# Two one-head attention levels: the softmax sum taken ahead of the scores, its log put into the shift, products over half the image; GpSimd's filter taps in one run

### Which function is being tuned?

```python
def _L2_conv_ref(x, Wq, bq, Wk, bk, Wv, bv, alpha):      # "level 2"
    q = einsum('mc,bcn->bmn', Wq, xf) + bq                # MID = 16 rows
    k = einsum('mc,bcn->bmn', Wk, xf) + bk
    v = einsum('oc,bcn->bon', Wv, xf) + bv
    wmat = softmax(einsum('bmi,bmj->bij', q, k), axis=-1)
    y = einsum('bcj,bij->bci', v, wmat)
    return alpha[0] * y + x
def _L3_conv_ref(x, ...):                                 # "level 3"
    xs = bn_relu(conv2d(x, w_sam, 1), ...)
    xs = sam(xs, w_qk, w_v, gamma_sam)     # one-head attention, scale 1/sqrt(16), plus xs
    xc = bn_relu(conv2d(x, w_cam, 1), ...)
    xc = cam(xc, gamma_cam)                # softmax of the channels' Gram matrix, plus xc
    return conv2d(concatenate([xs, xc], axis=1), w_out, 1)
```

### Which lines change?

The two levels get a new scheme. After `max1` and its maximum, ScalarE takes the exponential of those first scores in place in PSUM with the sum per query (`es1`), then the logarithm of the sums of a half's chunks (`ln1`); VectorE subtracts it from the negated maximum (`sh1`), in a rounded and a remainder part, TensorE turns both into two rows (`row1`), VectorE copies them under the queries, and the second scores' exponential (`st1`) comes out normalised. `st1` and `pv1` work on halves of 256 and 320 queries in place of chunks of 128; `pv1` has the values as the stationary operand, so that its result has channels on partitions: no column of ones, no division, no transposes back. The residual is added once per half. Level 2's values are moved out of PSUM by VectorE in place of ScalarE. GpSimd runs the low parts of the second filter straight behind its middle taps, ahead of its inputs of the first image, and the wait for VectorE's last low part is gone. The image's parts are rows 12 to 24, then 0 to 12, in place of 0 to 13, then 13 to 24. The filler products are three ahead of one `st1` of level 2, and none in level 3.

```diff
-FILL = {"load": 9, "max": 1, "stats": 6, "hn": 8, "row1": {(3, 0): 2},
-        "st1": {(2, 0): 2, (2, 1): 2, (3, 0): 2}}
+FILL = {"load": 9, "max": 1, "stats": 6, "hn": 8, "st1": {(2, 0, 0): 3}}
+LATE_CHUNKS = [(0, 1), (2, 3, 4)]
+RESIDUAL = {(1, 1): (11, H), (0, 2): (0, 11), (0, 1): (0, 10), (1, 2): (10, H)}
+PARTS = [(12, H), (0, 12)]
+LATE = """
+max1 2 0 D, max1 2 4 C, max1 2 1 A, es1 2 0, es1 2 4, max1 2 2 B, max1 2 3 D, es1 2 1, ln1 2 0, es1 2 3,
+es1 2 2, vT1 2 0 C, vT1 2 1 C, sh1 2 0, vc1 2, ln1 2 1, row1 2 0 A, st1 2 0 0 D, sh1 2 1, st1 2 0 2 C,
+row1 2 1 B, st1 2 0 1 A, pv1 2 0 1 D, st1 2 1 0 B, st1 2 1 1 C, pv1 2 0 4 D, pv1 2 0 0 D, st1 2 1 2 A,
+pv1 2 1 1 D, pv1 2 1 2 D, pv1 2 1 0 D, pv1 2 1 3 D, pv1 2 1 4 D, pv1 2 0 3 D, pv1 2 0 2 D, conv 0 42, qk 3 0 A,
+conv 0 12, conv 1 8, qk 3 1 B, vT1 3 0 D, conv 1 10, max1 3 0 A, es1 3 0, max1 3 1 B, es1 3 1, vT1 3 1 D, ws1,
+max1 3 3 A, ln1 3 0, conv 1 4, sh1 3 0, max1 3 2 D, conv 1 5, es1 3 3, max1 3 4 B, es1 3 2, row1 3 0 A,
+es1 3 4, conv 1 9, st1 3 0 0 D, ln1 3 1, st1 3 0 1 A, sh1 3 1, pv1 3 0 1 D, pv1 3 0 0 D, row1 3 1 A,
+st1 3 0 2 B, pv1 3 0 2 D, pv1 3 0 3 D, st1 3 1 2 A, st1 3 1 1 B, pv1 3 0 4 D, pv1 3 1 4 D, relu1, st1 3 1 0 A,
+pv1 3 1 3 D, pv1 3 1 2 D, ycT B, pv1 3 1 1 D, pv1 3 1 0 D, gram B, conv 2 12, PcT B, conv 2 6, cam_out B,
+conv 2 54
+"""
...
@@ GpSimd
             wino_middle(1)
+            wino_lows(1)
             wino_inputs(0)
-            pool.wait_ge(wino_in_lo[0][WINO[-1]], 1)
-            wino_lows(1)
             wino_middle(2)
@@ ScalarE
+            s.preload_act_table_set("natural_log_exp_and_others")
...
+            def sums1(n, c):
+                rows = CHUNKS[c][1]
+                t = wait_full(act, ("max1", n, c))
+                act.wait_ge(nrm1_ready[n], of_level("max1", n).index(("max1", n, c)) + 1)
+                s.activation(t.ap[0:rows, :, 0:NH], t.ap[0:rows, :, 0:NH], ACT.Exp, bias=nrm1[0:rows, c:c + 1],
+                             accum_out=sum1[0:rows, c:c + 1])                    .then_inc(sum1_ready[n] if c in (last_sum(n, 0), last_sum(n, 1)) else t.drained, 1)
+            def logs1(n, g):
...
+                s.activation(log, sum1[:, of], ACT.Ln).then_inc(log1_ready[n], 1)
+            def exps1(n, g, i):
+                of = key_pair(i)
+                rows = CHUNKS[of[-1]][1]
+                t = wait_full(act, ("st1", n, g, i))
+                cols = query_half(g)
+                s.activation(probs1[0:rows, of[0]:of[-1] + 1, cols], t.ap[0:rows, 0:len(of), 0:cols.stop - cols.start],
+                             ACT.Exp).then_inc(t.drained, 1)
@@ VectorE
-            def normalise1(n, c):
-                rows = CHUNKS[c][1]
-                t = wait_full(dve, ("pv1", n), c + 1)
-                link(v.reciprocal(rec1[0:rows, c:c + 1], pv_tile(n, c)[:, C:C + 1]))
-                v.tensor_scalar(attT[0:rows, c, :], pv_tile(n, c)[:, 0:C], rec1[0:rows, c:c + 1], None, ALU.mult)\
-                    .then_inc(t.drained, 1)
+            def shifts1(n, g):
+
+                dve.wait_ge(nrm1_ready[n], max(of_level("max1", n).index(("max1", n, c)) for c in LATE_CHUNKS[g]) + 1)
+                dve.wait_ge(log1_ready[n], of_level("ln1", n).index(("ln1", n, g)) + 1)
+                of, log, shift = small_columns(n, g)
+                v.tensor_tensor(shift1_rows[:, of, 0], nrm1[:, of], log, ALU.subtract).then_inc(shift1_ready[n], 1)
+                link(v.tensor_tensor(shift, nrm1[:, of], log, ALU.subtract))
+                dve.wait_ge(shift1_ready[n], of_level("sh1", n).index(("sh1", n, g)) + 1)
+                v.tensor_tensor(shift1_rows[:, of, 1], shift, shift1_rows[:, of, 0].bitcast(F32), ALU.subtract)                    .then_inc(uses["max1", n, last_sum(n, g)].drained, 1)
+            def row1(n, g):
+                t = wait_full(dve, ("row1", n, g))
+                cols = query_half(g)
+                v.tensor_copy(q_stack1[SZ1:SL1, cols], t.ap[0:2, 0, 0:cols.stop - cols.start]).then_inc(t.drained, 1)
@@ TensorE
-                for j in range(NC):
-                    ins = mm(pv_tile(n, c), probs1[:, j, at:at + wide], vT1[:, j, :], start=j == 0, stop=j == NC - 1)
-                ins.then_inc(uses["pv1", n].full, 1)
-
-            def transposed(n, c):
-                at, rows = CHUNKS[c]
-                wait_drained(pe, ("pv1", n), c + 1)
-                t = take(pe, ("yT", n))
-                nc.tensor.transpose(y_cols(n, at, at + rows), attT[0:rows, c, :], w("ident")[0:rows, 0:rows])\
-                    .then_inc(t.full, 1)
+            def scores1(n, g, i):
+                cols = query_half(g)
+                t = take(pe, ("st1", n, g, i))
+                warm(t.ap[:, 0], FILL["st1"].get((n, g, i), 0))
+                wait_drained(pe, ("row1", n, g))
+                wait_drained(pe, ("qk", n, 1))
+                for j in key_pair(i):
+                    k_at, rows = CHUNKS[j]
+                    ins = one(t.ap[0:rows, j % 2, 0:cols.stop - cols.start], k_stack1[0:SL1, k_at:k_at + rows],
+                              q_stack1[0:SL1, cols])
+                ins.then_inc(t.full, 1)
+            def weighted1(n, g, j):
...
+                wait_drained(pe, ("st1", n, g, j // 2))
+                cols, products = query_half(g), of_level("pv1", n, g)
+                ins = mm(y_cols(n, cols.start, cols.stop), vT1[:, j, :], probs1[:, j, cols],
+                         start=products[0] == ("pv1", n, g, j), stop=products[-1] == ("pv1", n, g, j))
+                if products[-1] == ("pv1", n, g, j):
+                    ins.then_inc(t.full, 1)
```

More of the change, by code:

```diff
@@ L149, in _whole_use @@
     return {"pv": ("acc", *step[1:2]), "den": ("acc", *step[1:2]), "vT": ("vT",)}.get(step[0], step)
-def _late_order():
[L156 to L169, removed]
@@ new lines @@
+max1 3 3 A, ln1 3 0, conv 1 4, sh1 3 0, max1 3 2 D, conv 1 5, es1 3 3, max1 3 4 B, es1 3 2, row1 3 0 A,
[4 more added lines that the diff above has]
+"""
+def _late_order():
+    steps, pairs = [], {}
+    for words in (item.split() for item in LATE.split(",")):
+        step = (words[0], *(int(word) for word in words[1:] if word.isdigit()))
+        steps.append(step)
+        if words[-1] in "ABCD":
+            pairs[_late_use(step)] = words[-1]
+    return steps, pairs
@@ L172, in _plan, with _late_use @@
+def _late_use(step):
+    return step[:2] if step[0] in ("vT1", "pv1") else step
 def _plan():
@@ L184, in _plan @@
             begun.add(use)
-    counts = {"qk": (1, 1), "vT1": (1, 2), "max1": (1, 1), "row1": (2, 3), "pv1": (NC, NC), "yT": (NC, len(RESIDUAL)),
+    counts = {"qk": (1, 1), "vT1": (1, 2), "max1": (1, 1), "row1": (1, 1), "st1": (1, 1), "pv1": (2, 2),
               "ycT": (1, 2), "gram": (1, 1), "PcT": (1, 1), "cam_out": (2, 2)}
[L189 to L194, removed]
+    steps, pairs = _late_order()
+    for s in steps:
+        use = s[:2] if s[0] == "conv" else _late_use(s)
+        if use in begun or s[0] != "conv" and use not in pairs:
             continue
@@ L203, in _plan @@
         else:
-            in_turn = s[0] in ("max1", "row1") and s[1] == 2
-            plan.append((use, next(turns) if in_turn else pairs.get(use) or pairs[s[0]], *counts[s[0]]))
+            plan.append((use, pairs[use], *counts[s[0]]))
     return plan
@@ L313, in program @@
         k_stack1 = sb("k_stack1", [N], F32R)
-        vT1 = sb("vT1", [NC, C + 1])
-        nrm1 = sb("nrm1", [NC], F32R)
-        rec1 = sb("rec1", [NC])
+        vT1 = sb("vT1", [NC, C])
+        nrm1, sum1 = (sb(n, [NC]) for n in ("nrm1", "sum1"))
+        shift1_rows = sb("shift1_rows", [NC, 2], F32R)
+        lo_rows3 = sb("lo_rows3", [1])
         pads = {(name, part): sb(f"{name}_{part}", [PH, PW], F32R) for name, part in (("x3", "h"), ("x3", "l"))}
@@ L327, in program @@
         xs, xc, y = (spent[:, (NC + i) * N:(NC + i + 1) * N].rearrange("p (r c) -> p r c", r=H) for i in range(3))
-        ycT, attT = (spent[:, (NC + 3 + 2 * i) * N:][:, 0:NC * C].rearrange("p (c o) -> p c o", c=NC) for i in range(2))
+        ycT = spent[:, (NC + 3) * N:][:, 0:NC * C].rearrange("p (c o) -> p c o", c=NC)
         cexp, cprob, cprobT = (spent[:, (NC + 7) * N + i * C:(NC + 7) * N + (i + 1) * C] for i in range(3))
@@ L380, in program @@
         summed = [[[sem(f"summed{g}{t}{i}") for i in range(2)] for t in range(2)] for g in range(2)]
+        nrm1_ready, sum1_ready, log1_ready, shift1_ready = (
+            {n: sem(f"{name}{n}") for n in (2, 3)} for name in ("nrm1_ready", "sum1_ready", "log1_ready", "shift1_ready"))
         hi_ready = {n: sem(f"qk{n}_hi_ready") for n in (2, 3)}
@@ L395, in program, with query_half, key_pair, of_level @@
         pieces = {2: HALVES, 3: [(r0 * W, (r1 - r0) * W) for r0, r1 in PARTS]}
[L397 to L403, removed]
-        def y_cols(n, at, to):
-            start = 512 - RESIDUAL[0][1] * W
-            return uses["yT", n].flat[:, start + at:start + to]
+        def query_half(g):
```

(158 more changed lines are left out.)

49 lines of the change are left out of this document (19 added, 30 removed).

### Where does the old version spend its time?

One profiled execution on the slowest core, in us unless ns is written; L12 is line 12 of the kernel. 1 busy time (PEld: TensorE's weight loads), 2 busy tenths in 40 slices (PEclk: granted clock), 3 DMA queues, 4 the chain that ended last, 5 costly groups with the idle time before them and its releaser, 6 DMA issues.

```text
span 111.3 us, 2071 instructions; the slowest of 8 cores (109.7 to 111.3 us)
## 1 busy us (share of the span) xinstructions
PE 103.7 (93%) x735; PEld 79.5 (71%) x735; DVE 70.7 (63%) x167; ACT 55.7 (50%) x116; POOL 57.3 (51%) x61
## 2 busy tenths in 40 slices
PE   6995999799989999999999999999999999999990
PEld 2554654567766555557769889999779988689980
DVE  6572256699989753657856366916774531989951
ACT  4196531999898887005365460234543365050510
POOL 8980002099995066208999932400599991424200
PEclk9999589999999999999999999999999999999998
DMA  2789991035400000000000000000000000000002
GB/s 77 170 145 299 308 285 46 9 91 121 106 3 0 0 6 0 0 0 0 6 0 0 0 0 6 3 0 0 0 0 6 0 0 0 0 0 6 3 0 106
DMA packets 3226, 5.01 MB, mean 45 GB/s; under 512 B 1424, under 2 KB 2064, under 8 KB 3216
## 3 DMA queue, kind: packets, MB, share of 16 engines
q1 hardware_dynamic: 2928, 4.57, 15.1%
q10 hardware_dynamic: 288, 0.31, 1.4%
HBM read 3.70 MB, written 0.29 MB: 36 GB/s over the span
## 4 chain that ended last, share of the span: by engine, by line
PE 82%; ACT 6%; DMA 4%; DVE 2%; issue 2%; ACTq 0%; DVEq 0%
PE ps_D L1391 11%; PE ps_B L1077 10%; PE ps_C L1330 9%; PE ps_A L1077 8%; PE ps_C L1307 7%; PE ps_C L1077 7%; PE ps_D L1077 6%; PE ps_D L1330 4%; DMA wts<-weights 4%; PE ps_C L1233 3%; PE ps_B L1233 2%; PE ps_D L1136 2%; PE ps_C L1251 1%; PE ps_A L1398 1%; PE ps_B L1413 1%
## 5 line engine op out<-in xcount | busy, mean ns | idle before, releaser
L1391 PE MATMUL ps_D<-vT,probs 128*128 128x129 f32 (+1 forms) x100 | 13.2, 278 | 0.0
L1391 PEld LDWEIGHTS ps_D<-vT,probs 128*128 128x128 f32 (+1 forms) x100 | 11.8, 180 | 0.5 <-issue 0.2
L567 POOL TENSOR_TENSOR wino_l<-conv_f,wino_h 128x384 fp32r<-128x384 f32 x6 | 6.0, 1006 | 8.8 <-DVE k_stack L980 8.5
L738 ACT ACTIVATE q_stack<-probs 128x312 fp32r<-128x312 f32 x8 | 3.7, 461 | 12.4 <-DVE probs L433 12.3
L933 DVE TENSOR_REDUCE nrm<-ps_A 128x1 fp32r<-128x576 f32 (+1 forms) x7 | 5.3, 755 | 4.5 <-PE ps_A L1077 4.5
L529 POOL TENSOR_TENSOR q_stack<-pair_sums,qk_parts 32x576 fp32r<-32x576 f32 x4 | 5.6, 1404 | 4.9 <-ACT pair_sums L657 4.6
L1077 PE MATMUL ps_B<-q_stack,k_stack 97*128 97x128 f32 (+5 forms) x50 | 7.8, 277 | 0.0
L459 POOL TENSOR_TENSOR pair_sums<-probs 128x576 f32<-128x576 f32 x3 | 4.7, 1572 | 5.8 <-ACT probs L684 5.7
L1077 PEld LDWEIGHTS ps_B<-q_stack,k_stack 97*128 97x128 f32 (+3 forms) x50 | 6.0, 177 | 1.4 <-ACT q_stack L701 1.0
L707 ACT ACTIVATE probs<-ps_B 128x512 f32<-128x512 f32 (+1 forms) x8 | 4.3, 539 | 5.3 <-PE ps_B L1077 5.3
L939 DVE RECIPROCAL rec<-ps_D 128x1 f32<-128x1 f32 (+1 forms) x10 | 1.7, 166 | 7.8 <-PE ps_D L1391 7.8
(11 more groups left out here) (296 smaller groups left out, 289.9 us busy)
## 6 DMA issues: line engine op xcount, KB each, us to landing
conv_f<-conv_w SPq DMA_DIRECT2D x4, 576.0 KB, 9.0
k_stack<-qk_parts SPq DMA_DIRECT2D x12, 72.0 KB, 2.1
wts<-weights SPq DMA_DIRECT2D x1, 461.0 KB, 5.2
probs<-x SPq DMA_DIRECT2D x1, 288.0 KB, 3.3
wts<-weights ACTq DMA_DIRECT2D x1, 208.5 KB, 4.5
out<-probs SPq DMA_DIRECT2D x1, 156.0 KB, 1.8
out<-probs SPq DMA_DIRECT2D x1, 132.0 KB, 1.8
wts<-weights SPq DMA_DIRECT2D x1, 128.0 KB, 2.4
```

The source lines that it names most:

```text
L567: g.tensor_tensor(wino_l[:, n, i], whole, wino_h[:, n, i].bitcast(F32), ALU.subtract)\
L1391: ins = mm(pv_tile(n, c), probs1[:, j, at:at + wide], vT1[:, j, :], start=j == 0, stop=j == NC - 1)
```

### How long did it take before?

| | |
|---|---|
| time, median of 3 runs | 112.11 us (112.05 to 113.47) |
| profiled execution: its own time, span of its slowest core | 113.15 us, 111.3 us |
| busy: PE, PEld, DVE, ACT, POOL | 93%, 71%, 63%, 50%, 51% |
| chain that ended last, by engine | PE 82%; ACT 6%; DMA 4%; DVE 2%; issue 2% |
| level 2, from the first `max1` to the first product of `conv 0` | 53.07 to 66.71 us |
| level 3's attention beside `conv 1`, to the first product of `conv 2` | 75.60 to 97.17 us |
| the four filler products of `row1` and `st1` in level 3 | 1.1 us of PE |

### Faster or slower?

Change in run time: +2.1%.

The changed kernel took 115.0 us (median of 4 runs, 114.43 to 116.41) against 112.08 us for the kernel before on the same chip: the ratio is 1.0213, with a 95% interval of 1.0108 to 1.0317. One of the changed kernel's four runs (116.41 us) fell in a slower state of the chip, and the ratio is taken over the others, which is why it is less than the ratio of the medians. The kernel is slower, by 1 to 3%; the forecast was 108.9 us.

The account below looks back on a forecast made before the run. TensorE was taken to bound both levels, from 53 us to the end; 112.1 us less 0.7 won in level 2 and 2.5 in level 3 gave 108.9 us, range 106.6 to 111.8.

Parts of the forecast that it names:

- GpSimd's order gives nothing directly, since its filters are early enough.: GpSimd's low parts of the second filter ahead of the first image's inputs: no direct gain.
- TensorE's work taken away: Both levels: cheaper scores and weighted products, no transposes, 2.6 us less a level; level 3 also loses 1.1 us of fillers.
- Level 2's latency: Level 2: nothing hides the new steps' latency; first convolution at about 66.2 us for 66.7, about 0.7 won with transposes.
- Level 3's waits: Level 3: convolution covers most latency; of 3.7 us taken from TensorE 1.2 return as waits, 2.5 us won.
- that of weighted products for the first exponentials: Level 3, TensorE: weighted products wait for the first exponentials, part of the 1.2 us of returning waits.
- that of scores for the late copy: Level 3, TensorE: scores wait for the late copy, part of the 1.2 us of returning waits.
- the strongest way to the other side: Level 2, 54 to 60 us: thin stretch lowers TensorE's clock, level 3's waits grow to 3 us: 112.8 us, not faster.

Follow-up runs that it names:

- two other runs: The changed kernel with ScalarE's outer taps rounded earlier, ratio 0.9815; the changed kernel with eight filler products ahead of level 3's maxima, 115.11 us, ratio 1.0111.

### Why was the prediction wrong?

**The main cause.** GpSimd's new order put four low parts of a filter ahead of its inputs of the first image, and these low parts had to wait 5.42 us for taps that ScalarE rounds, which the new step list had moved back by 5.1 us (from 62.9 to 68.0 us on cores that reached level 2 at the same time). The inputs ran at 72.98 us, VectorE stood idle 6.23 us for them with level 3's queries and keys behind it, and the stretch from the first convolution to the channels' Gram matrix took 30.6 us where filler products held TensorE's clock up, against 27.4 us with GpSimd's order put back: 3.2 us. A fall of TensorE's clock behind the late start added up to 1.75 us more, by core. With GpSimd's order put back (the inputs ahead of the low parts, and the wait for VectorE between them) the kernel measured 0.989 of the time before, and with ScalarE's taps rounded ahead of the image's input, GpSimd's new order kept, 0.982.

**The accounts of one core.** The slowest core of the changed kernel and a core of the kernel before reached level 2 at the same time (51.39 and 51.38 us) and ended at 113.1 and 110.1. The 3.0 us are: -0.66 in level 2; -1.57 for the new level 3 (27.40 against 28.97); +3.17 for the late inputs (30.57, with the clock held up, against 27.40); +1.75 for the clock's fall (32.32 against 30.57); +0.30 at the end. These are two cores chosen because they reached level 2 together; the slowest core of the kernel before reached it 1.3 us later and ended at 111.3. The medians of the measured times differ by 2.9, the means that the ratio compares by 2.4.

**The step that failed: "GpSimd's order gives nothing directly, since its filters are early enough."** The forecast priced GpSimd's new order at nothing; it cost the 3.2 us and the fall of the clock behind them. It asked when the filters' consumer needs them, and the filters were early indeed. It didn't ask what now stands behind them in GpSimd's queue, nor what the low parts themselves wait for. Both were in the code: the low parts wait for ScalarE's two rounded taps, and ScalarE's place for those taps hangs on the first convolution step of the list that the change rewrote. The low parts as such were free: ahead of the inputs but without the wait they left the stretch at 27.2 us.

**TensorE's work taken away.** 2.6 us in level 2 and 3.7 in level 3 were forecast (with its filler products); TensorE's busy time fell by 2.06 (13.67 to 11.61) and 3.69 us (28.71 to 25.02, GpSimd's order put back). Some 0.35 us of the second are level 2's last two transposes, which stood behind the first products of the convolution. So both levels gave a little less than forecast, 5.75 us in place of 6.3 together.

**Level 2's latency.** Forecast: about 0.5 us won up to the convolution. Measured: 0.66 us (13.93 to 13.27), on every core whose clock held. The first shifted score came 6.2 us behind the level's start, as forecast (about 6.3), the first weighted product at 7.6 (about 7.3), and from there to the convolution it took 5.6 us in place of 6.2. This step was right within some tenths.

**Level 3's waits.** Forecast: 1.2 of the 3.7 us come back, 2.5 won. With the late inputs out of the way TensorE's idle time in the stretch still rose from 0.26 to 2.37 us, so 2.1 came back and 1.57 were won; and the last stretch to the end became some 0.4 us longer. The forecast named two waits: that of weighted products for the first exponentials came (0.65 us), that of scores for the late copy did not show. What it left out is that the exponentials for the sums are taken in place in PSUM and so keep a pair of banks from the next maxima's scores: 0.84 us in level 3, and 1.03 us in level 2. The other two waits are for ScalarE's output of the first convolution (0.60 us) and for its copy of the values out of PSUM (0.28 us). Of the 0.4 us, 0.16 is a wait for ScalarE's rounding of the second image's input; the rest was not traced to its end. The waits were put at about half of what they are: even without the main cause the kernel would have stood 1.9 us under the one before, by the cores of either that reached level 2 at 51.4 us (they ended at 108.2 and 110.1), and 1.2 us by the ratio of 0.989, not 3.2.

**The clock.** The forecast named a fall of TensorE's clock as the strongest way to the other side, in level 2. In the changed kernel it fell in level 3, where the late start left TensorE busy for 1.44 us of 3; eight filler products in that gap kept it at 1.00, and so did the earlier start with GpSimd's order put back. In level 2 it fell too, on single cores of two other runs, where the level took 13.76, 14.24 and 14.28 in place of 13.27 us: it is a real price of the new level 2, of about 0.5 to 1.0 us on such a core, but not the cause here.

**What the old wait did.** The kernel before, with GpSimd's new order alone and so without its wait for VectorE, took 1.008 of its time. Its low parts found their taps rounded (0.29 us of wait), but then GpSimd's next filter ran beside VectorE's subtractions of two SBUF operands: two of them took 2.50 us together, where they took 1.09 beside an idle GpSimd. The page "SBUF — State Buffer" of the Trainium skill, section "Who interferes with whom", says that a VectorE instruction with two SBUF inputs contends with a GpSimd instruction that reads SBUF. The trace agrees, with those two numbers. In the new levels this slowdown fits into VectorE's slack as long as the inputs come early: the two subtractions took 2.51 us with ScalarE's taps earlier, and the stretch was no longer for it. In the changed kernel there was no slack left. Between the stackings of level 3's two halves VectorE ran two operations of two SBUF operands beside GpSimd's third filter in 1.30 and 1.28 us, where each took 0.48 with GpSimd's order put back, and TensorE stood idle 2.11 us for the stacking behind them. By these figures some 1.6 us of the 3.2 (an estimate; no run takes them apart) are this slowdown, which the late inputs brought onto the path.

### What carries over to other kernels?

When work is moved ahead in an engine's queue, ask two things of it: what it waits for itself, and what now stands behind that wait; that its result is early says nothing of either. When a step list gives the order of several engines, a rewritten list also moves operations that merely hang on one of its steps, on engines that the change does not name. Work that comes late also runs beside neighbours that it used to miss, as VectorE's beside GpSimd's next filter here. And an idle stretch that a late operand makes on TensorE can be charged twice, once as the wait and again as half the clock behind it, so the price of a missed start is read per core.

### What did the runs show of the hardware?

On one program and one execution, the clock's fall after the same thin stretch cost the eight cores very different amounts (the stretch took 30.61 to 32.32 us, against 30.55 to 30.58 where the clock held). It went first by how long the clock stayed down: four cores had a mean granted clock of 0.966 to 0.967 over the whole kernel and took 32.11 to 32.32 us, the other four 0.983 to 0.985 and 30.61 to 31.53 us. Among these four it went by when: the two whose clock was down between 79 and 85 us and at 1.00 from then on lost next to nothing (30.61 and 30.78), the two whose clock was at 1.00 until 82 and down between 82 and 88 took 31.38 and 31.53. That the earlier fall was hidden in waits is likely, but no run shows it. GpSimd's elementwise pass of 384 columns took 1.00 us alone and, beside VectorE's operations of two SBUF operands, mostly 1.24 to 1.26 us and once 1.50, so both sides of that contention pay.
